# Second attention of a fused transformer kernel: maxima split one place earlier, branch mix in halves, maxima's turn behind the weighted values; no GpSimd drain at block ends

**Profiler page.** The page is one execution under the profiler, slowest core; times in us unless marked ns, Lnnn a source line. Parts: engine busy times, 40 slices in busy tenths (PEclk is TensorE's granted clock), DMA queues, the critical chain, the costliest instruction groups (busy, mean ns, idle before and its releaser), DMA issues. The chain is left out here.

```text
span 861.5 us, 14852 instructions
## 1 busy us (share of the span) xinstructions
PE 639.8 (74%) x4843; PEld 476.8 (55%) x4843; DVE 512.0 (59%) x1774; ACT 414.3 (48%) x808; POOL 344.8 (40%) x478
## 2 busy tenths in 40 slices
PE   2989899459999999999523578778888740148994
PEld 2877777337778767877411345545545430036772
DVE  0467755835756666565104567787776428867761
ACT  1354432145775685577121364566655711037771
POOL 2134424465455337452312352445433412034753
PEclk9999999769999999999855697888877955569998
DMA  6244214245554355442211122123210004015552
GB/s 189 64 125 159 86 50 147 75 134 154 115 117 131 92 132 111 133 80 28 30 37 46 50 81 63 59 87 100 62 55 27 25 34 152 0 58 148 149 109 31
DMA packets 73872, 75.94 MB, mean 88 GB/s; under 512 B 8037, under 2 KB 66449, under 8 KB 73553
## 3 DMA queue, kind: packets, MB, share of 16 engines
q1 hardware_dynamic: 61217, 59.32, 22.0%
q0 software_dynamic: 10928, 15.57, 10.7%
q10 hardware_dynamic: 1664, 0.27, 0.2%
HBM read 52.20 MB, written 22.94 MB: 87 GB/s over the span
## 5 line engine op out<-in xcount | busy, mean ns | idle before, releaser
L1866 DVE CUSTOM_DVE_ANT_0 c_sn<-c_ps_s,k_mask 128x128 f32<-128x128 f32 (+1 forms) x256 | 75.8, 352 | 57.4 <-PE c_ps_s L2004 57.2
L1390 PE MATMUL b_ps_y<-b_w2h,b_hh 128*128 128x256 f16 x320 | 87.3, 273 | 4.7 <-DVE b_xl L1283 4.4
L1200 POOL DMA_INDIRECT res<-b_y,b_s_idx x40 | 71.4, 1786 | 41.6 <-ACT b_y L1242 31.8
L1698 POOL TENSOR_SCALAR_AFFINE_SELECT c_pr<-c_pr 128x512 f32<-128x512 f32 x64 | 42.8, 669 | 111.3 <-ACT c_pr L1757 110.3
L1390 PE MATMUL b_ps_y<-b_w2l,b_hh 128*128 128x256 f16 x320 | 87.2, 273 | 0.0
L1390 PE MATMUL b_ps_y<-b_w2h,b_hl 128*128 128x256 f16 x320 | 87.2, 273 | 0.0
L1274 DVE TENSOR_TENSOR b_hl<-b_h,b_hh 128x640 f16<-128x640 f32 x64 | 52.9, 826 | 38.7 <-ACT b_hh L1222 38.5
L1186 POOL DMA_INDIRECT e_xg<-rows,e_g_idx x35 | 38.2, 1093 | 81.9 <-DVE e_g_idx L1301 67.8
L2032 PE MATMUL c_ps_v<-c_pr,k_vx 128*64 128x256 f32 (+1 forms) x512 | 65.2, 383 | 5.1 <-POOL c_pr L1698 4.8
L1757 ACT ACTIVATE c_pr<-c_ps_t 128x768 f32<-128x768 f32 x64 | 51.7, 807 | 16.0 <-PE c_ps_t L2018 16.0
L1355 PE MATMUL b_ps_h<-b_xh,e_w1h 128*128 128x320 f16 x256 | 56.7, 304 | 1.8 <-DVE b_xl L1283 1.0
(11 more groups left out here) (404 smaller groups left out, 1771.7 us busy)
## 6 DMA issues: line engine op xcount, KB each, us to landing
e_w<-in_L_ffn_W_dram SPq DMA_DIRECT2D x16, 1024.0 KB, 5.6
d_w<-in_L_ffn_W_down_dram SPq DMA_DIRECT2D x8, 640.0 KB
k_ks<-kT SPq DMA_DIRECT2D x48, 64.0 KB, 2.7
c_qs<-q SPq DMA_DIRECT2D x48, 64.0 KB, 2.3
d_w<-in_L_ffn_W_up_dram SPq DMA_DIRECT2D x4, 682.0 KB, 5.5
rows<-a_rows SPq DMA_DIRECT2D x8, 264.0 KB, 2.7
rows<-c_rows SPq DMA_DIRECT2D x8, 264.0 KB, 2.2
a_x_in<-in_x_dram SPq DMA_DIRECT2D x8, 256.0 KB, 3.4
```

The costliest lines, as they stand in the source:

```text
L1200: pool.indirect_dma_start(out=dram["res"], out_offset=bass.IndirectOffsetOnAxis(ap=s_idx[u][:, j:j + 1], axis=0), in_=y[:, j, :], in_offse ...
L1390: last = pe.matmul(ps_y[(j + CT) % 2][:, 0:D], a, b[:, f, :], start=(f == 0 and k == 0), stop=(f == FC - 1 and k == 2))
L1698: pool.affine_select(out=late, in_=late, compare_op=ALU.is_ge, fill=0.0, base=0, pattern=[[0, 2], [0, 2], [1, P]], channel_multiplier=-1). ...
L1866: dve.tensor_tensor_reduce(sn[r][:, a:b], ps_s[:, r, a:b], mask[:, a:b], -1.0, 3.0e38, ALU.add, ALU.min, mx[g % 2][:, q, r, j:j + 1]).then ...
```

**Old kernel.**

| what | value |
|---|---|
| median of 3 runs | 862.32 us (861.89 to 863.67) |
| the profiled execution's own time | 863.22 us |
| its span in the profile | 861.5 us |
| mean granted TensorE clock | 0.861 of full |
| busy: TensorE / VectorE / ScalarE / GpSimd | 74% / 59% / 48% / 40% |
| 500 to 700 us: busy TensorE / VectorE / ScalarE / GpSimd | 160.02 / 139.31 / 115.75 / 81.41 us |
| maxima of one pair of heads (line 1866, four operations) | 629.48 to 630.59 us |
| second sum, o (line 1956) | 0.69 us |
| the logits' two operations (lines 1899, 1902) | 0.17 us each |
| statistics (lines 1846, 1850, 1852) | 524.54 to 525.89 us |

**Reference program.**

```
for sl, dr in zip([256, 512, 1024], [1, 2, 4]):
    o, l = _branch(q, k, v, sl, dr, L)      # softmax attention and its logsumexp
    outs.append(o); lses.append(l)
lse_all = jnp.stack(lses, 0)[..., None]
m = lse_all.max(0)
w = jnp.exp(lse_all - m)
w = w / w.sum(0)
out = sum((o * wi.astype(o.dtype) for o, wi in zip(outs, w)))
out = out.transpose(0, 2, 1, 3).reshape(B, L, E)
return out @ Wo.T + bo
```

**Change tried.** On VectorE the split of the maxima moves from the start of place 4 to place 3, right behind the last maxima of the element. The branch mix becomes two operations, one half at place 2 and one at place 3. The two sums move from place 3 to place 4, and stand there behind the next pair's maxima, the logits and the statistics. On TensorE the turn of the split maxima at place 4 moves behind the weighted values and the turn of the pair before, and ScalarE's copy of it moves behind its copy of the weighted values. The wait counts follow. The four blocks are opened with `no_gpsimd_drain=True`; the diff below shows one of them.

```diff
--- before.py
+++ after.py
@@ -1605,7 +1605,7 @@
         def halves(bank):
             return bank[:].rearrange("p (c t) -> p c t", c=2)
 
-        block = ctx.enter_context(nc.Block())
+        block = ctx.enter_context(nc.Block(no_gpsimd_drain=True))
         res_t = dram["res"][0:S.N, :].rearrange("(b j p) d -> b p j d", b=B, p=P)
         rows_t = dram["rows"].rearrange("(b j p) d -> b p j d", b=B, p=P)
         out_t = out.rearrange("b (j p) d -> b p j d", p=P)
@@ -1767,7 +1767,7 @@
 
                 done(act, s_ot, (n * GROUPS + i + 1) * 2)
                 if i == 0:
-                    after(act, s_mix, n, 2)
+                    after(act, s_mix, n, 2, 2)
                 act.activation(acc[n % 2][:, :, 4 * i:4 * i + 4, :].rearrange("p q h e -> p q (h e)"),
                                ps_o[:].rearrange("p (q e) -> p q e", q=2), ACT.Copy).then_inc(s_acc, 1)
 
@@ -1780,14 +1780,12 @@
                         exps(n, p + 1)
                     if p + 1 == HH and within(g):
                         exps(g, 0)
+                    if within(n):
+                        taken(n, p)
                     if p == 4 and within(g):
                         after(act, s_pm, g)
-                        if within(n):
-                            after(act, s_pv, n * HH + p)
                         landed(act, s_mst, g, 2)
                         act.activation(mrow[g % 2][:], ps_v[0:4 * HH, T:2 * T], ACT.Copy).then_inc(s_mrow, 1)
-                    if within(n):
-                        taken(n, p)
                     if p in (2, 4, 6) and within(n):
                         gathered(n, p // 2 - 1)
                     if p == 0 and within(m):
@@ -1869,7 +1867,11 @@
             def step(n):
                 e, f, g, m, l = n + 3, n + 2, n + 1, n - 1, n - 2
                 for p in range(HH):
-                    if p == 4 and within(g):
+                    if p < 4 and within(g):
+                        maxima(g, p + 4)
+                    if p >= 4 and within(f):
+                        maxima(f, p - 4)
+                    if p == 3 and within(g):
                         u = g % 2
                         after(dve, s_mx, g, 0, 4 * HH)
                         after(dve, s_pm, g, 2)
@@ -1885,10 +1887,6 @@
                         dve.scalar_tensor_tensor(out=nmc[u][:], in0=mhl[u][:, :, :, 0, :], scalar=-80.0 / MS,
                                                  in1=mhl[u][:, :, :, 1, :], op0=ALU.max, op1=ALU.add)\
                             .then_inc(s_nmc, 1)
-                    if p < 4 and within(g):
-                        maxima(g, p + 4)
-                    if p >= 4 and within(f):
-                        maxima(f, p - 4)
                     if p == 0 and within(f):
                         after(dve, s_qh, f)
                         landed(dve, s_qst, f, 2, 32)
@@ -1944,12 +1942,15 @@
                             after(dve, s_an, m)
                             dve.tensor_tensor(aw[:], al[:], an[:], ALU.add).then_inc(s_aw, 1)
                             after(dve, s_aw, m)
-                            dve.tensor_tensor(mix[:], acc[v][:, :, :, 0:BR * (HD + 1)]
-                                              .rearrange("p q h (b e) -> p (q h) b e", b=BR)[:, :, :, 0:HD],
-                                              aw[:].unsqueeze(3).to_broadcast([P, 2 * H, BR, HD]), ALU.mult)\
+                        if p in (2, 3):
+                            q = p - 2
+                            hq = slice(q * H, (q + 1) * H)
+                            dve.tensor_tensor(mix[:, hq], acc[v][:, q, :, 0:BR * (HD + 1)]
+                                              .rearrange("p h (b e) -> p h b e", b=BR)[:, :, :, 0:HD],
+                                              aw[:, hq].unsqueeze(3).to_broadcast([P, H, BR, HD]), ALU.mult)\
                                 .then_inc(s_mix, 1)
-                        if p == 3:
-                            after(dve, s_mix, m)
+                        if p == 4:
+                            after(dve, s_mix, m, 0, 2)
                             dve.tensor_tensor(mix2[:], mix[:, :, 0, :], mix[:, :, 1, :], ALU.add).then_inc(s_mix2, 1)
                             after(dve, s_mix2, m)
                             after(dve, s_pot, m, 1)
@@ -2026,6 +2027,8 @@
                 if j == 0:
                     after(pe, s_vx, n, 0, 2)
                     after(pe, s_mrow, n)
+                if j == 5 and within(n + 1):
+                    after(pe, s_mrow, n + 1)
                 done(pe, s_av, i)
                 for part, (a, b) in enumerate(((0, T), (T, QK))):
                     for r in range(2):
@@ -2057,20 +2060,20 @@
                         scores(g, p + 4)
                     if p >= 4 and within(f):
                         scores(f, p - 4)
-                    if p == 4 and within(g):
-                        after(pe, s_mlo, g)
-                        done(pe, s_av, n * HH + p)
-                        for q in range(2):
-                            last = pe.matmul(ps_v[0:4 * HH, T + (1 - q) * P:T + (2 - q) * P],
-                                             mhl[g % 2][:, q, :, :, :].rearrange("p r l b -> p (r l b)"), ident_h[:],
-                                             start=True, stop=True)
-                        last.then_inc(s_pm, 1)
                     if within(n):
                         weighted(n, p)
                     if p >= 1 and within(n):
                         turned(n, p - 1)
                     if p == 0 and within(m):
                         turned(m, HH - 1)
+                    if p == 4 and within(g):
+                        after(pe, s_mlo, g)
+                        done(pe, s_av, n * HH + p + 1)
+                        for q in range(2):
+                            last = pe.matmul(ps_v[0:4 * HH, T + (1 - q) * P:T + (2 - q) * P],
+                                             mhl[g % 2][:, q, :, :, :].rearrange("p r l b -> p (r l b)"), ident_h[:],
+                                             start=True, stop=True)
+                        last.then_inc(s_pm, 1)
                     if p == 2 and within(l):
                         after(pe, s_xn3, l, 0, 2)
                         after(pe, s_xT, min(f, B - 1))
```

**Forecast.** VectorE was taken as the limit in the middle of each second-attention step, with TensorE waiting at its lower clock. Near +1.5 us for later o and +3 for the clock, minus 3 for drains, gave 863.5 us, range 859 to 868.

**Outcome.** Change in run time: -0.35%.

The changed kernel takes 860.29 us (median of 20 runs, 854.96 to 866.57) against 862.98 us for the kernel before on the same chips (20 runs, 860.28 to 867.17). The ratio is 0.9965 with a 95% interval of 0.995 to 0.9981, so it is faster by 0.35%, some 3 us. The profiled execution took 859.83 us, with a span of 858.1 us and a mean granted clock of 0.862.

What follows compares the result with a forecast made beforehand.

Steps and rivals of the forecast that it cites:

- The loss in the second attention: Second attention: o ready later delays TensorE's turn of o, and its lower clock lasts further; +4.5 us together.
- its two halves: Second attention's loss: near +1.5 us from the later turn of o, and +3 us from the lower clock lasting further.
- the forecast's steps: Turn of o: 0.8 us later in three full steps, 0.4 before them, 0.5 and 1.5 sooner in two, last pays 0.5.
- the signs forecast: Turn of o: later in three full steps, the one before and the last; sooner in the first without statistics and the next.
- 7.7 us were counted: VectorE in a full step, start of mix to o: mix halves, maxima, split, logits, statistics and two sums, 7.7 us.
- the clock that should stay low for longer: TensorE idles just before the turn of o, so lower clock lasts into two next head pairs; 0.5 to 1 us in four steps, +3.
- the gain at the block ends: Four block ends: GpSimd reaches its barrier 0.5 to 0.9 us after VectorE; if that is the drain, 3 us back.
- The way to the other side: Second attention and block ends: clock not low longer, all four drains saved in full; 860 us or a little under.

**Why the prediction was right and where it was wrong.**

The main cause of the measured 3 us: without the GpSimd drain, the next block starts sooner after a block that issued indirect DMAs. From the end of the last such issue, the second block's end fell from 10.22 to 4.03 us and the last one's from 6.19 to 3.36 us. The reordering of the second attention took more than half of that gain back. With the drains taken out alone the kernel took 855.72 us, 7.1 us less than the kernel before beside it (862.81 us).

The forecast was 863.5 us, a little slower; 860.29 us was measured. It was a sum of a loss in the attention and a gain at the block ends.

- **The loss in the second attention, put at 4.5 us, came out, for the reason given.** The trace has 4.47 us more there, and the reordering alone, with the drains kept, was 4.6 us slower (867.37 us; 6.2 us more in its trace). In five traces with the old order this stretch takes 245.2 to 246.9 us, in the two with the new one 251.4 and 253.1. The two sums that give o were put behind the next maxima, the logits and the statistics, and TensorE turns o in the same place ahead of everything of the next. With only the sums put back to place 3, the reordered kernel with its drains took 853.91 us, 13.5 us less than with the sums deferred. The waits of TensorE between 460 and 700 us (total us, times, longest us) before:

```profile
PE c_ps_v L2064 <- DVE c_mhl L1880: 6.5, 6, 1.2
PE c_ps_a L1982 <- DVE c_o L1956: 1.9, 1, 1.9
```

and after:

```profile
PE c_ps_a L1983 <- DVE c_o L1957: 15.6, 7, 3.5
```

- **That its two halves added up so closely is luck.** For the turn of o, the forecast's steps add up to +1.3 us (it wrote near +1.5). From the turn or product that comes before it to the turn of o, the traces have +0.49; +0.94, +0.71 and +1.17; -0.58; -0.91; -0.27 and, in the last, +0.67 us: the signs forecast, with one step that the forecast left out (-0.27), but +2.2 us in all. In the three full steps VectorE took 8.0 to 8.1 us from the start of the mix to the end of o, where 7.7 us were counted. For the clock that should stay low for longer the forecast had 3 us. From the turn of o to the turn two places on, four steps have +0.40, -0.26, +1.11 and -0.02 us, 1.2 us in all, and only one step's output product ran mostly at the lower level (3.08 us in place of 2.03). The remaining 1.0 us are spread over the rest of the steps.
- **The step that failed is the gain at the block ends, put at 4 times 0.8 us, 3 us in all.** It was read off the 0.4 to 0.8 us by which GpSimd's drain instruction starts behind VectorE's. That distance says nothing of the drain, since VectorE's own instruction there moves with it: at the first end from 177.9 to 171.4 us, at the last from 860.7 to 857.4. Without the drains the ends are 1.36, 6.19, -0.07 and 2.83 us shorter, 10.3 us in all; 2.9 us are given back behind the first. Net that is 7.4 us in the traces, and 7.1 us in the runs with the drains alone taken out, and not 3 us. A sign of it stood in the trace of before: 10.2 us passed between the end of the last scatter's issue and the next start, while that scatter lands 3.9 us after the start of its issue, 2.4 us after its end. The four ends are not alike: the blocks issue 5, 75, 0 and 32 indirect DMAs, and the end without any stayed as long as it was (9.68 and 9.75 us).
- **Not foreseen: 2.9 us are given back at once.** At the first end the barrier came 3.6 us sooner (1.1 in place of 4.7 us after the last gather's issue), but no more than 1.4 us reach TensorE, since its first matmul then waits for the last gathers. GpSimd starts its fills sooner, at 181.41 in place of 187.01 us, and VectorE's copy of the gates now begins inside them.

This is the changed kernel's timeline there:

```profile
181.41 5.31 POOL L1150 MEMSET k_ks<- 128x2048 f16 x3
...
181.76 5.00 DVE L1288 COPY b_gate<-e_xg 128x5 f32<-128x5 f32 x1
181.83 4.94 DVE L1291 COPY b_b<-e_b1T 128x8 f32<-128x8 f32 x1
...
186.95 1.28 ACT L1217 ACT_TABLE_LOAD   x1 [5.57 <-DVE b_b L1291]
```

The copy ends at 186.76, the fills at 186.72 us, and ScalarE, which needs the bias that the second copy brings, starts its table load 2.8 us later than in the kernel before, where the copies were done ahead of the fills:

```profile
183.78 0.16 DVE L1288 COPY b_gate<-e_xg 128x5 f32<-128x5 f32 x1
...
184.18 1.28 ACT L1217 ACT_TABLE_LOAD   x1 [0.77 <-DVE b_b L1291]
...
187.01 5.31 POOL L1150 MEMSET k_ks<- 128x2048 f16 x3
```

With the drain kept at the first end alone and the order of before, the copy takes 0.16 us. The stretch from the last gather's issue to the first biased product is then 1.5 us shorter than with all four drains out (31.23 against 32.77 us). The kernel took 852.8 us against 855.72, a difference that the overlapping runs do not secure. The Trainium skill, SBUF — State Buffer, section Who interferes with whom, says that VectorE's copies can enter a mode that takes the port pair it shares with GpSimd, and that the one that comes second is blocked entirely and not just slowed. The trace agrees: the fills began first (181.41 against 181.76 us), and the copy took 5.00 us in place of 0.16, to within 0.04 us of their end. The Trainium skill has the lock last for the whole of the holder's instruction; here the copy waited out three fills of some 1.8 us each, which stand back to back.

The way to the other side that the prediction named, all four drains saved in full with a time of 860 us or a little under, is the time that came out, but for the most part not for its reasons: the loss in the attention was there in full, if with less of it from the clock (1.2 us in place of 3), and the drains were worth more than twice what it gave them.

**What to carry to other kernels.**

Look at a barrier as the time from the last useful work ahead of it to the first behind it, at each of its places, and not by the order in which the engines' last instructions appear. That time is only the most that can be won: of 10.22 us at one end 4.03 stayed without the drain, and of 9.68 us at another all of it. When work is moved later on one engine, look at what the consumer's fixed order has behind it: o was needed by TensorE ahead of the whole next place, and deferring it by three pieces of VectorE work cost more than the shortened wait for the split gave. Where a start moves earlier, look at what the engines do in the first microseconds behind it, since a collision there can take the gain back; here the first barrier's drain was better kept, by 1.5 us in the traces.

**What the runs showed of the hardware.**

- A GpSimd drain at the end of a block costs although GpSimd's program has waited for its scatters by semaphore: 6.2 us in a block with 75 indirect DMAs and 2.8 us in one with 32. It doesn't carry over: with the drain kept only at the last end, behind 112 indirect DMAs of which the block itself issued 32, that end took 6.19 us as before, and the end of a block without indirect DMAs took no longer with 80 undrained ones behind it.
- The count within a block does not set the price alone: 6.2 and 2.8 us are 0.083 and 0.088 us for each indirect DMA, but the first block issues 5, and its barrier came 3.6 us sooner without the drain. Its last gathers are not waited for by GpSimd's program and are still under way there, which may be what that drain waits for; this was not tested.
- A VectorE copy of 5 columns took 5.00 to 5.15 us in all four kernels without the first drain, where it started inside three back-to-back GpSimd fills (5.31 us together), and 0.16 us in all four with it.
- The stretch up to the first block's last gather, in unchanged code, differed by 4.5 us between the eight traces (171.1 to 175.6 us), more than the whole effect of the change.
